# Softmax sums applied once per tile in the first layer, with half of the own tile's sums folded on GpSimd

## The chip, the cores and the metric

The kernel runs on the eight cores of one Trainium2 chip, one program on all of them, each with its own slice of the input. A time is the device time of the slowest core in microseconds. No core talks to another.

## The reference, cut to what matters

Four sequences of 256 tokens and 512 features go through two post-norm layers. Core `2b + half` gives out 128 tokens, its *own tile*; the other 128 tokens of its sequence are the *context tile*, computed for the second layer's keys and values.

```
x = layernorm(x + attn0(x))      # 32 heads of 16, 8 key heads, 4 query heads each; causal
x = layernorm(x + x @ W.T + bias)        # W dequantized: q_scales * (q_vals - 128)
x = layernorm(x + attn1(x))      # 32 heads of 128, 8 key heads, ALiBi on sqrt distance
x = layernorm(x + x @ w)         # w from 64 x 512 int8 codes

# attn0, for each head:
p = softmax(where(causal, q @ k.T / 4, -1e9));  out = p @ v;  then out @ Wo + bo
```

All matrix products keep float32 accuracy: an operand is split into a high and a low part, and three matmuls are made for one.

## The kernel before, in words

Every engine has its own program, written out by hand in order; semaphores tie them together. The first layer's attention works in 16 *units*. Unit `n` is key head `n % 8` of a tile: units 0 to 7 are the own tile (256 keys, two turned *parts* each), units 8 to 15 the context tile (128 keys, one part each). Units 16 to 23 belong to the second layer. A loop over `n` from 0 to 15 stands in each engine's program, and I call one pass of it a round. A unit goes through these steps:

- `scores0` (TensorE, L1183 on): four heads' scores into two PSUM banks, three units ahead of the turns.
- `unit_min` (VectorE, L346): adds the mask, clips, writes the scores to SBUF buffer `n % 4` and takes the row minimum; a call does two heads (a *half*).
- `unit_exp` (ScalarE, L361): exp in place for two heads, each with its row sum by the accumulator, which is read by an instruction of its own.
- `unit_rec` (VectorE, L370) the reciprocal of the sums, and `unit_norm` (GpSimd, L380) the exps times it, in place; for unit 14 VectorE does this itself (L385).
- `unit_turn` (TensorE, L400): four transposes turn a part into a PSUM bank; `part_hi` (ScalarE, L420) and `part_lo` (VectorE, L426) bring it to SBUF as high and low parts.
- `values0` (TensorE): turned part times values, all eight units of a tile summed in one PSUM bank (rows are head dimension by key head, columns query head by token).

A tile's bank is then taken by `out_hi` (L434, ScalarE) and `out_lo` (L442, VectorE) and projected with Wo (`project_out0`), in halves in rounds 10 and 11 for the own tile. Bias and sum (`attn_sum`), the norm (`norm_stats`, `norm_moments`, `norm_rstd` on GpSimd, `norm_apply`), the turn (`turn_x`) and its two parts (`x_turn_hi`, `x_turn_lo`) lead to the dequantized linear layer `linear0`, whose two halves have the last three units' values between them. GpSimd also splits Wo's low parts (`wo0_split_hi`, `wo0_split_lo`) between the norms, adds biases, and splits a quarter of each weight chunk (`split_lo_pool`, L567); VectorE dequantizes WF (`wf_split`, L933) and splits the other quarters (L560). ScalarE makes the WF high parts (`wf_split_hi`), GpSimd three low parts and VectorE one.

All loads are issued by SyncE and ScalarE; the weight chunks have four SBUF slots, and SyncE waits for a chunk's splits before it reuses the slot. `hold` waits for a semaphore ahead of a no-op, so that the next instruction is not taken earlier. Before the first round TensorE runs two `warm_up` matmuls on zeros.

## Time and profile before

| what | value |
|---|---|
| time, median of 3 runs | 197.07 us (195.97, 197.07, 206.78) |
| the profiled execution | 196.13 us |
| its span on the slowest core, core 0 | 194.3 us (cores: 191.7 to 194.3) |
| busy TensorE, VectorE, ScalarE, GpSimd | 174.6, 159.0, 138.3, 108.8 us |
| own tile's units (25 to 48 us) | ScalarE 22.90, TensorE 21.46, VectorE 21.33, GpSimd 21.11 of 23.00 |
| GpSimd's norms of the exps (L383), both layers | 23 instructions, 38.8 us |
| ScalarE's accumulator reads (L366) | 96 instructions, 18.9 us |
| granted TensorE clock from 15 to 170 us, core 0 | 1.00 |

The span runs from the first to the last instruction of a core. Busy times count the work of an engine, not its waits; a reported duration holds some 0.05 to 0.1 us in which the next instruction has already begun, so the distance from one start to the next is the better price. The engines' names in the rows are PE (TensorE), DVE (VectorE), ACT (ScalarE), POOL (GpSimd), SP (SyncE).

### The profile page before, as it was taken

How to read it: one execution, taken by the hardware profiler on the slowest of the kernel's cores; microseconds unless marked ns; L12 is line 12 of the kernel's file. 1: busy time of each engine (PE TensorE's matmuls, PEld its weight loads, DVE VectorE, ACT ScalarE, POOL GpSimd, SP SyncE). 2: the span in 40 equal slices, each digit the busy share in tenths (PEclk: the TensorE clock that was granted, in tenths of full speed). 3: DMA queues.
4: the chain of work that ended last, by engine and by line, in shares of the span. 5: the costliest groups of instructions: out<-in, count | busy, mean ns of one | idle time of the engine just before them, and what ended most of it. 6: DMA issues, size and time to landing. Idle time of an engine off the chain costs nothing. (4 is left out here: it accounts for less than half of the span.)

```text
span 194.3 us, 3330 instructions; the slowest of 8 cores (191.7 to 194.3 us)
## 1 busy us (share of the span) xinstructions
PE 174.6 (90%) x1011; PEld 146.9 (76%) x1011; DVE 159.0 (82%) x416; ACT 138.3 (71%) x370; POOL 108.8 (56%) x84
## 2 busy tenths in 40 slices
PE   7599769999998897999998998999999999989950
PEld 5399658888875784887897987887888788866830
DVE  6365799988899899677699659999898999887373
ACT  6366899999999745455854676997888888973200
POOL 8155598989377743642370307395949394934001
PEclk9979999999999999999999999999999999999995
DMA  5991789999930006375546600847576736000001
GB/s 74 270 349 47 163 226 244 229 317 322 352 150 0 3 0 216 93 226 180 192 189 216 221 0 0 244 192 241 191 263 194 260 150 216 3 2 2 0 0 54
DMA packets 6721, 30.57 MB, mean 157 GB/s; under 512 B 944, under 2 KB 1968, under 8 KB 3760
## 3 DMA queue, kind: packets, MB, share of 16 engines
q1 hardware_dynamic: 6272, 29.90, 47.7%
q10 hardware_dynamic: 432, 0.46, 1.4%
q8 instruction: 8, 0.13, 0.3%
q14 instruction: 9, 0.07, 0.1%
HBM read 27.74 MB, written 0.26 MB: 144 GB/s over the span
## 5 line engine op out<-in xcount | busy, mean ns | idle before, releaser
L383 POOL TENSOR_TENSOR scores_sb<-scores_sb,rowrec 128x1024 f32<-128x1024 f32 (+1 forms) x23 | 38.8, 1687 | 38.6 <-DVE rowrec L373 29.6
L366 ACT ACTIVATE scores_sb<-scores_sb,rowmin 128x256 f32<-128x256 f32 (+1 forms) x96 | 44.6, 472 | 7.8 <-DVE rowmin L356 7.6
L560 DVE TENSOR_TENSOR Wl<-raw,Wh 128x512 fp32r<-128x512 f32 x54 | 48.7, 932 | 0.0
L567 POOL TENSOR_TENSOR Wl<-raw,Wh 128x512 fp32r<-128x512 f32 x26 | 39.0, 1512 | 13.4 <-ACT Wh L553 13.4
L553 ACT ACTIVATE Wh<-raw 128x512 fp32r<-128x512 f32 x80 | 44.8, 626 | 1.9 <-PE bank L1237 1.8
L356 DVE CUSTOM_DVE_ANT_0 scores_sb<-bank,tables 128x256 f32<-128x256 f32 (+1 forms) x96 | 31.8, 374 | 3.1 <-PE bank L1201 1.5
L428 DVE TENSOR_TENSOR PTl<-bank,PTh 128x512 fp32r<-128x512 f32 x40 | 26.7, 683 | 1.1 <-ACT PTh L424 0.9
L416 PE MATMUL bank<-first,scores_sb 128*128 128x128 f32 x160 | 23.1, 275 | 2.6 <-POOL scores_sb L383 2.4
L424 ACT ACTIVATE PTh<-bank 128x512 fp32r<-128x512 f32 x40 | 23.1, 595 | 3.3 <-PE bank L416 3.1
L416 PEld LDWEIGHTS bank<-first,scores_sb 128*128 128x128 f32 x160 | 18.3, 141 | 7.2 <-POOL scores_sb L383 3.8
L366 ACT ACTIVATION_READ_ACCUMULATOR scores_sb<-scores_sb,rowmin 128x1 f32 x96 | 18.9, 197 | 0.0
L461 POOL TENSOR_TENSOR rstd<-vareps,minus_half 128x1 f32<-128x1 f32 x5 | 3.7, 740 | 19.1 <-DVE vareps L1133 13.3
L1143 PE MATMUL bank<-Wh,XTh 128*128 128x512 f32 x32 | 12.9, 405 | 0.1
L1145 PE MATMUL bank<-Wh,XTl 128*128 128x512 f32 x32 | 12.7, 397 | 0.0
L1144 PE MATMUL bank<-Wl,XTh 128*128 128x512 f32 x32 | 12.6, 395 | 0.0
L440 ACT ACTIVATE OTh<-bank 128x512 fp32r<-128x512 f32 x10 | 5.9, 594 | 9.1 <-PE bank L1396 8.3
L1237 PE MATMUL bank<-Wh,OTh 128*128 128x512 f32 x40 | 11.6, 411 | 0.1
L1201 PE MATMUL bank<-stacked 128*128 128x256 f32 x56 | 10.1, 303 | 1.1 <-DMA stacked<-terms_lo 1.1
L1237 PE MATMUL bank<-Wl,OTh 128*128 128x512 f32 x40 | 11.1, 394 | 0.0
L1237 PE MATMUL bank<-Wh,OTl 128*128 128x512 f32 x40 | 10.9, 395 | 0.0
L1143 PE MATMUL bank<-KTh,QTh 128*128 128x256 f32 x32 | 9.5, 297 | 1.5 <-DVE KTl L538 0.8
L445 DVE TENSOR_TENSOR OTl<-bank,OTh 128x512 fp32r<-128x512 f32 x10 | 6.9, 686 | 4.3 <-ACT OTh L440 4.2
(150 smaller groups left out, 422.3 us busy)
## 6 DMA issues: line engine op xcount, KB each, us to landing
raw<-chunks_in SPq DMA_DIRECT2D x20, 1024.0 KB, 5.5
W0raw<-w_in SPq DMA_DIRECT2D x5, 256.0 KB, 7.9
wo<-wo_in SPq DMA_DIRECT2D x1, 1024.0 KB, 9.8
qv<-q_vals_in SPq DMA_DIRECT2D x1, 1024.0 KB, 8.1
qs<-q_scales_in SPq DMA_DIRECT2D x1, 1024.0 KB, 10.3
stacked<-terms_hi SPq DMA_DIRECT2D x4, 192.0 KB, 3.4
scores_sb<-xt_in SPq DMA_DIRECT2D x2, 256.0 KB, 7.4
stacked<-terms_hi SPq DMA_DIRECT2D x4, 128.0 KB, 3.0
```

Of the source, the lines that this page charges most:

```text
L356: last = nc.vector.tensor_tensor_reduce(out=scores_sb[:, i, h, 0:w], in0=score_bank(n, half)[:, (h % 2) * S:(h % 2) * S + w], in1=table, s ...
L366: last = nc.scalar.activation(row, row, ACT.Exp, bias=rowmin[:, i, h:h + 1], scale=-1.0, accum_out=rowsum[:, i, h:h + 1])
L383: nc.gpsimd.tensor_tensor(view, view, scale, ALU.mult).then_inc(norm_done, 1)
L416: last = nc.tensor.transpose(turned_bank(p)[:, h * P:(h + 1) * P], scores_sb[:, n % SBUFS, h, part * P:(part + 1) * P], ident)
L424: nc.scalar.activation(PTh[:, p % PARTS, :], turned_bank(p)[:], ACT.Copy).then_inc(pt_hi, 1)
L428: nc.vector.tensor_tensor(PTl[:, p % PARTS, :], turned_bank(p)[:], PTh[:, p % PARTS, :].bitcast(F32), ALU.subtract).then_inc(pt_lo, 1)
L553: nc.scalar.activation(Wh[s][:, j, :], raw[(c - 2) % SLOTS][:, j, :], ACT.Copy).then_inc(w_hi, 1)
L560: nc.vector.tensor_tensor(Wl[s][:, j, :], raw[(c - 2) % SLOTS][:, j, :], Wh[s][:, j, :].bitcast(F32), ALU.subtract).then_inc(w_lo_dve, 1)
L567: nc.gpsimd.tensor_tensor(Wl[s][:, j, :], raw[(c - 2) % SLOTS][:, j, :], Wh[s][:, j, :].bitcast(F32), ALU.subtract).then_inc(w_lo_pool, 1)
L1143: nc.tensor.matmul(out_ap, lh, rh, start=start, stop=False)
L1145: return nc.tensor.matmul(out_ap, ll, rh, start=False, stop=stop)
L1237: done = nc.tensor.matmul(out_ap, (xh, xh, xl)[kind][:, c, :], (wh, wl, wh)[kind][:, c, :], start=(first and i == 0), stop=(last and i == ...
```

## The change

The exps of the first layer are no longer normalised one by one. The turned exps go into `values0` as they are, and a tile's output bank is multiplied once by the reciprocals of the sums. For that the reciprocals of a tile (128 tokens by 32 heads) are spread over the 16 head dimensions by GpSimd (`spread_recs`), turned by TensorE into bank 3 (`turn_recs`), copied to SBUF by ScalarE (`take_recs`), and VectorE multiplies the bank in place (`scale_out`), ahead of `out_hi`. ScalarE's accumulators give the sums but for heads 2 and 3 of units 0 to 7: those GpSimd folds in four dependent steps from 256 columns to 16 a head (`fold_sums`), and VectorE adds the last 16 for all units at once (`row_recs`).

Moved along with it: the WF high and low parts all go to GpSimd, behind the first spread; the Wo splits stand between the folds; unit 0's turns come ahead of the scores of unit 2; the context tile's scores are 128 columns wide, in one bank per unit, three banks in turn, and report all four heads at once; seven more warm-up matmuls (3 + 4 + 2 for 2); the values of unit 13 come ahead of `turn_x`; the first norm's statistics come a round later, and its moments and apply stand otherwise among VectorE's work; behind the attention `out_lo(1)` and the V0 splits stand behind `norm_moments`, and on GpSimd `norm_rstd` comes ahead of V0's split. A setting of the program shrinks the DMA scratch space.

```diff
@@ -88,7 +87,7 @@
...
 WARM = 10
-WARM_RAMP = 2
+WARM_AT = {1: 4, 2: 2}
 X_PARTS = 2
@@ -255,14 +260,20 @@
...
         def score_bank(n, half):
+            if NKV <= n < FIRST1:
+                return banks[(n - NKV) % 3]
             return banks[(2 * (n % 2) if n < FIRST1 else 0) + half]
+
+        def score_cols(n, h):
+            w = width(n)
+            at = h * P if NKV <= n < FIRST1 else (h % 2) * S
+            return slice(at, at + w)
...
         x_lo, wf_hi, wf_lo = sem("x_lo"), sem("wf_hi"), sem("wf_lo")
-        wf_lo_dve = sem("wf_lo_dve")
         w0_loaded = [sem(f"w0_loaded{i}") for i in range(len(W0_LOADS))]
@@ -348,13 +361,15 @@
...
                 v.wait_ge(pt_full, parts_before(n - SBUFS + 1))
+                if n - SBUFS < NKV:
+                    v.wait_ge(fold_step, 4 * (n - SBUFS) + 1)
             hold(v, scores_ready, 2 * n + half + 1)
...
                 last = nc.vector.tensor_tensor_reduce(
-                    out=scores_sb[:, i, h, 0:w], in0=score_bank(n, half)[:, (h % 2) * S:(h % 2) * S + w], in1=table,
+                    out=scores_sb[:, i, h, 0:w], in0=score_bank(n, half)[:, score_cols(n, h)], in1=table,
                     scale=scale, scalar=CEILING, op0=ALU.add, op1=ALU.min, accum_out=rowmin[:, i, h:h + 1])
@@ -363,8 +378,11 @@
...
                 row = scores_sb[:, i, h, 0:width(n)]
+                total = sums0[:, n // NKV, h, n % NKV:n % NKV + 1] if n < FIRST1 else rowsum[:, i, h:h + 1]
+                if n < NKV and half == 1:
+                    total = None
                 last = nc.scalar.activation(row, row, ACT.Exp, bias=rowmin[:, i, h:h + 1], scale=-1.0,
-                                            accum_out=rowsum[:, i, h:h + 1])
+                                            accum_out=total)
             last.then_inc(exp_done, 1)
@@ -400,14 +418,14 @@
...
             p = parts_before(n) + part
-            if n in NORM_DVE:
-                pe.wait_ge(norm_done_dve, NORM_DVE.index(n) + 1)
+            if n < FIRST1:
+                pe.wait_ge(exp_done, 2 * n + 2)
             else:
-                pe.wait_ge(norm_done, n + 1 - sum(m < n for m in NORM_DVE))
+                pe.wait_ge(norm_done, n - FIRST1 + 1)
                 if n == UNITS - 1:
-                    pe.wait_ge(norm_done_dve, len(NORM_DVE) + 1)
+                    pe.wait_ge(norm_done_dve, 1)
             if p == parts_before(FIRST1) - 1:
-                pe.wait_ge(scores_read, 2 * (FIRST1 - 2) + 1)
+                pe.wait_ge(scores_read, 2 * (FIRST1 - 2) + 2)
             elif p >= len(TURN):
@@ -431,9 +449,63 @@
...
+        def fold_sums(pool, n):
+            i = n % SBUFS
+            if n:
+                pool.wait_ge(fold_step, 4 * n)
+            hold(pool, exp_done, 2 * n + 2)
+            nc.gpsimd.tensor_tensor(fold[:], scores_sb[:, i, 2:GRP, 0:P], scores_sb[:, i, 2:GRP, P:S],
+                                    ALU.add).then_inc(fold_step, 1)
+            for step in range(1, 4):
+                w = P >> step
+                hold(pool, fold_step, 4 * n + step)
+                to = folded[:, :, n, :] if w == P // 8 else fold[:, :, 0:w]
+                nc.gpsimd.tensor_tensor(to, fold[:, :, 0:w], fold[:, :, w:2 * w], ALU.add).then_inc(fold_step, 1)
+
+        def row_recs(v, j):
+            if j == 0:
+                v.wait_ge(exp_done, 2 * NKV)
+                v.wait_ge(fold_step, 4 * NKV)
+                nc.vector.tensor_reduce(sums0[:, 0, 2:GRP], folded[:], mybir.AxisListType.X, ALU.add).then_inc(summed, 1)
+                v.wait_ge(summed, 1)
+            else:
+                v.wait_ge(exp_done, 2 * NKV * (j + 1))
+                v.wait_ge(spread_ready, j)
+            nc.vector.reciprocal(recs0[:], sums0[:, j]).then_inc(recs_ready, 1)
+
+        def spread_recs(pool, j):
+            if j:
+                pool.wait_ge(scaled, j)
+            hold(pool, recs_ready, j + 1)
+            nc.gpsimd.tensor_copy(spread[:], recs0[:].unsqueeze(3).broadcast_to([P, GRP, NKV, HD0])
+                                  ).then_inc(spread_ready, 1)
+
+        def turn_recs(pe, j):
+            pe.wait_ge(spread_ready, j + 1)
+            if j == 0:
+                pe.wait_ge(scores_read, 2 * NKV)
+            else:
+                pe.wait_ge(recs_taken, j)
+            for h in range(GRP):
+                last = nc.tensor.transpose(banks[RB][:, h * P:(h + 1) * P],
+                                           spread[:, h].rearrange("p g d -> p (g d)"), ident)
+            last.then_inc(recs_full, 1)
+
+        def take_recs(act, j):
+            act.wait_ge(recs_full, j + 1)
+            nc.scalar.activation(turned_recs, banks[RB][:], ACT.Copy).then_inc(recs_taken, 1)
+
+        def scale_out(v, j):
+            v.wait_ge(recs_taken, j + 1)
+            v.wait_ge(pv_done, (j + 1) * NKV)
+            nc.vector.tensor_tensor(turn_bank(j)[:], turn_bank(j)[:], turned_recs, ALU.mult).then_inc(scaled, 1)
+
         def out_hi(act, k):
...
-            act.wait_ge(pv_done, (k + 1) * NKV if k < TILES else FIRST1 + k - TILES + 1)
+            if k < TILES:
+                act.wait_ge(scaled, k + 1)
+            else:
+                act.wait_ge(pv_done, FIRST1 + k - TILES + 1)
             if k >= 2:
@@ -581,19 +652,17 @@
...
-        def wf_split_hi(act, i):
-            act.wait_ge(dequantized, i + 1)
-            nc.scalar.activation(Wh[1][:, i, :], qv[:, i, :].bitcast(F32), ACT.Copy).then_inc(wf_hi, 1)
+        def wf_split_hi(pool, i):
+            hold(pool, dequantized, i + 1)
+            nc.gpsimd.tensor_copy(Wh[1][:, i, :], qv[:, i, :].bitcast(F32)).then_inc(wf_hi, 1)
...
-        WO0_HI_AT = {1: 2, 3: 3}
-        WO0_LO_AT = {2: 1, 4: 2, 6: 3}
-
-        T_OUT, T_OUT_LO, T_WO, T_SUM, T_STATS, T_APPLY, T_X1 = 9, 10, 10, 12, 12, 13, 14
+        T_RECS = (NKV, FIRST1 - 2)
+        T_OUT, T_OUT_LO, T_WO, T_SUM, T_APPLY, T_X1 = 9, 10, 10, 12, 14, 14
@@ -689,22 +758,20 @@
...
             wo0_split_hi(pool, 1)
-            unit_norm(pool, 0)
-            wo0_split_lo(pool, 0)
-            for n in range(FIRST1):
-                if n == T_APPLY:
-                    hold(pool, consts_set, 3)
-                    norm_rstd(pool, LN["attn0", 0])
-                if n + 1 < FIRST1 and n + 1 not in NORM_DVE:
-                    unit_norm(pool, n + 1)
-                if n in WO0_HI_AT:
-                    wo0_split_hi(pool, WO0_HI_AT[n])
-                if n in WO0_LO_AT:
-                    wo0_split_lo(pool, WO0_LO_AT[n])
-                if n in WF_HI_AT and WF_HI_AT[n] < KC - 1:
-                    wf_split_lo(pool, WF_HI_AT[n])
-                if n == 7:
-                    add_bias(pool, 0, 0)
+            for n in range(NKV):
+                fold_sums(pool, n)
+                if n in (1, 2):
+                    wo0_split_hi(pool, n + 1)
+                if n in (3, 4, 5, 6):
+                    wo0_split_lo(pool, n - 3)
+            add_bias(pool, 0, 0)
+            spread_recs(pool, 0)
+            for k in range(KC):
+                wf_split_hi(pool, k)
+                wf_split_lo(pool, k)
+            hold(pool, consts_set, 3)
+            norm_rstd(pool, LN["attn0", 0])
+            spread_recs(pool, 1)
             add_bias(pool, 0, 1)
@@ -712,8 +779,8 @@
...
             add_bias(pool, 1, 0)
+            norm_rstd(pool, LN["ffn0", 0])
             chunk_lo("V0")
-            norm_rstd(pool, LN["ffn0", 0])
             chunk_lo("V1")
@@ -793,8 +860,12 @@
...
             unit_exp(act, 1, 0)
+            part_hi(act, 0)
             unit_exp(act, 1, 1)
-            for n in range(FIRST1):
+            part_hi(act, 1)
+            unit_exp(act, 2, 0)
+            unit_exp(act, 2, 1)
+            for n in range(1, FIRST1):
                 parts = list(range(parts_before(n), parts_before(n + 1)))
@@ -805,10 +876,10 @@
...
                 part_hi(act, parts[-1])
+                if n == NKV + 1:
+                    take_recs(act, 0)
                 if n == T_OUT:
                     out_hi(act, 0)
-                if n in WF_HI_AT:
-                    wf_split_hi(act, WF_HI_AT[n])
@@ -822,8 +893,10 @@
...
-            chunk_hi("V0")
+            take_recs(act, 1)
+            chunk_hi("V0", range(2))
             out_hi(act, 1)
+            chunk_hi("V0", range(2, KC))
             chunk_hi("V1", range(3))
@@ -956,26 +1028,29 @@
...
             unit_min(v, 1, 1)
+            part_lo(v, 0)
             unit_min(v, 2, 0)
             for n in range(FIRST1):
+                if n == FIRST1 - 3:
+                    part_lo(v, parts_before(n) - 1)
                 if n + 2 < FIRST1:
                     unit_min(v, n + 2, 1)
-                if n + 1 < FIRST1:
-                    unit_rec(v, n + 1)
-                if n == T_STATS + 1:
+                if n == FIRST1 - 3:
+                    norm_stats(v, LN["attn0", 0])
+                if n == 0:
+                    part_lo(v, 1)
+                if n == T_RECS[0]:
+                    row_recs(v, 0)
+                if n == T_RECS[1]:
+                    row_recs(v, 1)
+                if n == FIRST1 - 3:
                     norm_moments(v, LN["attn0", 0])
-                if n == FIRST1 - 3:
-                    part_lo(v, parts_before(n) - 1)
-                if n + 1 in NORM_DVE:
-                    unit_norm_dve(v, n + 1)
-                if n == FIRST1 - 2:
-                    v.wait_ge(wf_hi, KC)
-                    nc.vector.tensor_tensor(Wl[1][:, KC - 1, :], qv[:, KC - 1, :].bitcast(F32),
-                                            Wh[1][:, KC - 1, :].bitcast(F32), ALU.subtract).then_inc(wf_lo_dve, 1)
                 if n == FIRST1 - 1:
                     x_turn_lo(v, X1_TURN[0])
-                if n and n != FIRST1 - 3:
+                if n > 1 and n != FIRST1 - 3:
                     part_lo(v, parts_before(n) - 1)
+                if n == T_OUT:
+                    scale_out(v, 0)
                 if n == T_OUT_LO:
@@ -986,9 +1061,7 @@
...
                     norm_apply(v, LN["attn0", 0], 0)
-                if n == T_STATS:
-                    norm_stats(v, LN["attn0", 0])
-                for p in range(parts_before(n), parts_before(n + 1) - 1):
+                for p in range(parts_before(n), parts_before(n + 1) - 1) if n else ():
                     part_lo(v, p)
@@ -1015,12 +1088,13 @@
...
             linear_stats(v, 0, 0)
-            chunk_lo("V0", range(2))
-            out_lo(v, 1)
+            scale_out(v, 1)
+            chunk_lo("V0", range(1))
             linear_sum(v, 0, 1)
...
             norm_moments(v, LN["ffn0", 0])
-            chunk_lo("V0", range(2, KC))
+            out_lo(v, 1)
+            chunk_lo("V0", range(1, KC))
             norm_apply(v, LN["ffn0", 0], 0)
@@ -1191,17 +1265,24 @@
...
                         pe.wait_ge(a_read, a_use(f"q{h}") + 1)
-                    elif n >= 2 and h % 2 == 0:
+                    elif 2 <= n < NKV and h % 2 == 0:
                         pe.wait_ge(scores_read, 2 * (n - 2) + half + 1)
-                    scores = score_bank(n, half)[:, (h % 2) * S:(h % 2 + 1) * S]
+                    elif NKV <= n < NKV + 3 and h == 0:
+                        pe.wait_ge(scores_read, 2 * (NKV - 2) + n - NKV + 1)
+                    elif n >= NKV + 3 and h == 0:
+                        pe.wait_ge(scores_read, 2 * (n - 3) + 2)
+                    scores = score_bank(n, half)[:, score_cols(n, h)]
                     if direct:
...
                         last = nc.tensor.matmul(scores, stacked[:, g // 2, 1 + h, cols],
-                                                stacked[:, g // 2, (g % 2) * (GRP + 1)], start=True, stop=True)
-                    if h % 2 == 1:
+                                                stacked[:, g // 2, (g % 2) * (GRP + 1), 0:width(n)], start=True,
+                                                stop=True)
+                    if n < NKV and h % 2 == 1:
                         last.then_inc(scores_ready, 1)
+                    elif h == GRP - 1:
+                        last.then_inc(scores_ready, 2)
@@ -1288,15 +1369,23 @@
...
             scores0(1)
+            warm_up(3)
+            unit_turn(pe, 0, 0)
+            unit_turn(pe, 0, 1)
             scores0(2)
-            warm_up(WARM_RAMP)
             for n in range(FIRST1):
-                unit_turn(pe, n, 0)
+                if n:
+                    unit_turn(pe, n, 0)
+                if n in WARM_AT:
+                    warm_up(WARM_AT[n])
                 if n + 3 < FIRST1:
                     scores0(n + 3)
-                for part in range(1, parts_before(n + 1) - parts_before(n)):
+                for part in range(1, parts_before(n + 1) - parts_before(n)) if n else ():
                     unit_turn(pe, n, part)
+                if n == NKV + 1:
+                    turn_recs(pe, 0)
                 if n == T_X1:
+                    values0(n - 1)
                     turn_x(X1_TURN[0], LN["attn0", 0])
@@ -1304,8 +1393,9 @@
...
                     project_out0(0, half2)
+            turn_recs(pe, 1)
             linear0(0, 0)
-            for n in range(FIRST1 - 3, FIRST1):
+            for n in range(FIRST1 - 2, FIRST1):
                 values0(n)
```

## Rows read from the trace of the kernel before

**Rows 1.** Cores: span from first to last instruction, mean granted TensorE clock.
```profile
core 0: 194.3 us, clock 0.980
...
core 4: 191.7 us, clock 0.989
```

**Rows 2.** Timelines of TensorE on cores 0 and 4: start, us, instructions merged; the first turn_x.
```profile
63.26 0.62 PE L1260 MATMUL bank<-first,X 128*128 128x128 f32 x4
...
60.56 0.62 PE L1260 MATMUL bank<-first,X 128*128 128x128 f32 x4
```

**Rows 3.** Busy us by stretch, core 0: length, engines (instructions), granted clock, DMA, GB/s.
```profile
25.00:48.00 23.00, 21.46 (x137) 18.19 (x136) 21.33 (x93) 22.90 (x82) 21.11 (x15) 1.00 0.96 270
48.00:65.00 17.00, 14.96 (x88) 11.70 (x87) 15.76 (x66) 15.97 (x61) 11.26 (x11) 1.00 0.41 152
```

**Rows 4.** Timeline of ScalarE in the own tile: two exps with reads, a turned part's copy.
```profile
33.62 0.52 ACT L366 ACTIVATE scores_sb<-scores_sb,rowmin 128x256 f32<-128x256 f32 x1
34.02 0.21 ACT L366 ACTIVATION_READ_ACCUMULATOR scores_sb<-scores_sb,rowmin 128x1 f32 x1
34.11 0.52 ACT L366 ACTIVATE scores_sb<-scores_sb,rowmin 128x256 f32<-128x256 f32 x1
...
34.61 0.60 ACT L424 ACTIVATE PTh<-bank 128x512 fp32r<-128x512 f32 x1
35.08 0.52 ACT L366 ACTIVATE scores_sb<-scores_sb,rowmin 128x256 f32<-128x256 f32 x1
```

**Rows 5.** Timeline of VectorE, rounds 8 to 14: start, us, instructions.
```profile
47.28 0.28 DVE L356 CUSTOM_DVE_ANT_0 scores_sb<-bank,tables 128x128 f32<-128x128 f32 x1
...
51.30 0.29 DVE L356 CUSTOM_DVE_ANT_0 scores_sb<-bank,tables 128x128 f32<-128x128 f32 x1
...
51.73 0.69 DVE L936 SCALAR_TENSOR_TENSOR qv<-qv,qs 128x512 f32<-128x512 int32 x1
52.33 0.28 DVE L356 CUSTOM_DVE_ANT_0 scores_sb<-bank,tables 128x128 f32<-128x128 f32 x1
...
52.84 0.66 DVE L428 TENSOR_TENSOR PTl<-bank,PTh 128x512 fp32r<-128x512 f32 x1
53.42 0.68 DVE L445 TENSOR_TENSOR OTl<-bank,OTh 128x512 fp32r<-128x512 f32 x1
...
58.94 0.69 DVE L476 TENSOR_TENSOR Y<-bank,XB 128x512 f32<-128x512 f32 x1
...
62.63 0.54 DVE L467 TENSOR_SCALAR X<-Y,moments,rstd 128x512 f32<-128x512 f32 x1
```

**Rows 6.** Timeline of GpSimd: norms of 1024 and 512 elements, copy, bias add; [wait <- releaser].
```profile
22.72 1.89 POOL L383 TENSOR_TENSOR scores_sb<-scores_sb,rowrec 128x1024 f32<-128x1024 f32 x1 [1.96 <-DVE rowrec L373]
...
29.89 0.61 POOL L576 CAST Wh<-wo 128x512 fp32r<-128x512 f32 x1
...
45.55 1.04 POOL L383 TENSOR_TENSOR scores_sb<-scores_sb,rowrec 128x512 f32<-128x512 f32 x1
46.55 1.30 POOL L500 TENSOR_TENSOR XB<-X,bias_b 128x512 f32<-128x512 f32 x1
```

**Rows 7.** Timelines of VectorE (first two) and GpSimd behind the attention.
```profile
68.07 2.38 DVE L560 TENSOR_TENSOR Wl<-raw,Wh 128x512 fp32r<-128x512 f32 x2
...
72.12 0.15 DVE L457 TENSOR_SCALAR vareps<-moments 128x1 f32<-128x1 f32 x1
...
68.30 1.60 POOL L567 TENSOR_TENSOR Wl<-raw,Wh 128x512 fp32r<-128x512 f32 x1 [1.07 <-ACT Wh L553]
72.42 0.87 POOL L461 TENSOR_TENSOR rstd<-vareps,minus_half 128x1 f32<-128x1 f32 x1 [2.52 <-DVE vareps L457]
```

**Rows 8.** Timeline of TensorE: the linear's two halves around the last values, then turn_x.
```profile
65.20 0.72 PE L1237 MATMUL bank<-Wh,X1h 128*128 128x256 f32 x4
...
68.82 0.65 PE L1237 MATMUL bank<-Wh,X1h 128*128 128x256 f32 x4
...
73.79 0.76 PE L1260 MATMUL bank<-first,X 128*128 128x128 f32 x4 [0.58 <-DVE X L467]
```

25 lines of the change are left out of this document (15 added, 10 removed).

## The prediction

> **What bounds the kernel now.** I read the spans by core first. Core 0 is the slowest, at 194.3 us, and core 4 takes 191.7 [rows 1]. Then I looked for the place where they part. The first layer norm's result is turned on TensorE at 63.26 on core 0 and at 60.56 on core 4 [rows 2]; from there core 0 needs 131.0 us to its end and core 4 needs 131.1. So what is lost or won ahead of that turn reaches the end one for one, and everything behind it keeps its length as long as its own order is kept. The change lies between 20 and 76 us; that is where the sum has to be made.
>
> The busy times by stretch come next [rows 3]. From 25 to 48 us, the eight units of the core's own tile, ScalarE is busy 22.90 of 23.00 us, with TensorE at 21.46, VectorE at 21.33 and GpSimd at 21.11: ScalarE sets the pace, three others follow close. From 48 to 65 us, the eight units of the context tile, VectorE (15.76 of 17) and ScalarE (15.97) share the load. ScalarE's timeline says what a unit costs [rows 4]: an exp is followed after 0.40 us by the read of its accumulator, the next exp comes 0.09 later, and the copy of a turned part takes 0.47. Four exps with reads and two copies make 1.96 + 0.95, about 2.92 us a unit.
>
> **The change part by part, own tile.** Dropping the accumulator of two heads in each of eight units saves 2 x 0.09 = 0.19 us a unit on ScalarE; the normalisation leaves the way from the exps to the turns. The new pace is about 2.74 us. VectorE needs about 2.6 (21.33 over eight units [rows 3], less the reciprocals) and TensorE about 2.7 (21.46 over eight), so no more than that is to be had. Eight units give 1.5, so VectorE reaches the second half of unit 10 at about 45.8 instead of 47.28 [rows 5]: **-1.5**. The seven more warm-up matmuls stand where TensorE waits for scores_read and pt_lo, and cost nothing; if that cover went, they would cost 7 x 0.24 = 1.7 us once (from 65.20 to 68.82 stand twelve matmuls of half the width and nine of full width, 0.24 each [rows 8]). The turns of unit 0, moved ahead of the scores of unit 2, need only the values' low part, done before.
>
> **GpSimd's new work.** A two-input operation of 512 elements takes 1.30 us, one with a spread operand 1.04, and 1.89 for 1024 elements [rows 6]. The last two give a fixed part of 0.19. With it the full two-input slope is (1.30 - 0.19)/512 = 2.17 ns, and the four fold steps of 256, 128, 64 and 32 elements cost 0.74 + 0.47 + 0.33 + 0.26 = 1.80 us. Each of the last three waits for the one before. The trace has no wait of GpSimd on itself; its wait for VectorE's vareps lasts from 72.27 to 72.42, 0.15 us [rows 7]. With nothing for a self-wait the fold is 1.8, with 0.15 it is 2.25, and with 0.3, were the join slower, 2.7. I take 2.2, near the one row there is. GpSimd then has 8 x 2.2 + 2 x 0.6 + 4 x 1.25 = 23.8 us to do, from about 22.2 (the first normalisation begins at 22.72, less reciprocal, wake-ups and accumulator reads), with 0.6 idle for unit 1's exps: the last fold ends at 46.6. Every 0.1 us on a fold moves that by some 0.6, as the folds stand back to back from unit 2.
>
> For a longer add than any row has, the Trainium skill (GPSIMD Engine Reference, Performance versus the Vector engine) gives 4497 ns for 2048 elements. Drawn through that figure and the 1.30 of rows 6 the fixed part would be 0.23 and a fold 0.1 us dearer, an estimate; the sum would come out at 196.9 instead of 196.3. No run here shows an add of that length.
>
> **Rounds 8 to 10.** VectorE now waits in round 8 for all folds ahead of the one reduction and reciprocal. Its min ends at 46.2, the wait takes 0.4. The reduction and the reciprocal are not in the trace as such: no less than 0.2, no more than 0.7 (a 512-element operation is 0.60), I take 0.5. Queued behind are the last low part, the mins of unit 11 and the first dequantization. Pitches are 0.43 for half a unit's mins, 0.60 for a dequantization, 0.58 for a low part [rows 5]. The dequantization reads two SBUF operands, and such operations stand still while GpSimd runs one: two splits that take 0.60 each alone took 2.38 together beside a GpSimd split at 68.30 [rows 7]. GpSimd runs the bias add and the spread of the reciprocals then (0.61 as a plain copy, 1.04 as a spread operand [rows 6]; 0.8 taken), which costs 0.3. So unit 11's second mins end at 49.5. Now a chain no engine can shorten: exps of that half 0.8, part copy 0.48, take_recs 0.48, scale_out 0.7 on VectorE, which sits idle for about 1.2 us of it as it has already issued the wait, ending at 52.05. The mins, the dequantization, the mins and the low part that used to run beside ScalarE's copy stand behind it: 0.43 + 0.60 + 0.43 + 0.58, then the output's low part 0.68, done at 54.85. Before, it was done at 54.10 [rows 5]. So this stretch gives back 2.25 and the balance is **+0.75**. On ScalarE out_hi waits for the scale and unit 12's exps are behind it; VectorE is later anyway.
>
> **To the first linear.** The projection's first half begins when that low part is there, now at 54.9. The scores of unit 14 are half as wide, which gives 0.3; the attention sum comes at 59.25, against 58.94 [rows 5]. VectorE, fully queued, arrives at the same time, since the GpSimd splits of WF hold one dequantization up by about 0.3. The four WF copies leave ScalarE (4 x 0.5) but it now waits for VectorE; GpSimd's 4 x 1.9 us of WF work is done by 60, ahead of the norm's rstd. After the sum come mins 0.43, low part 0.6, mins 0.43, statistics 0.6, moments 0.35, a reciprocal and a low part 0.75; the apply starts at 63.05 against 62.63. The normalisation of unit 14 (0.6) and one WF split on VectorE are gone, but the unit-13 low part has moved ahead. Behind it the apply, the turn and the copy take 1.7; before, TensorE's last turn also waited for GpSimd's norm of unit 15, which is gone. The linear starts at 64.75 against 65.20 [rows 8]: **-0.45**. The second turned reciprocals (a spread of 0.8 and a turn of 0.4 after rstd) end ahead of that copy.
>
> Values of unit 13 now run in the wait for the apply, 0.7 less between the linear's halves: the last values end at 67.67 against 68.82, **-1.15**.
>
> **The collision behind it.** From the last values: linear half 1.45, sum, statistics, aggregate, vareps 1.4; so vareps ends 2.85 after them. In the new order out_lo (0.6) and two V0 splits (0.6 each) stand between vareps and apply, and GpSimd's V0 split comes right behind its rstd, about 0.8 after vareps. By the row pair at 68 us it takes the port after VectorE's first split and holds the second for 1.25. The apply begins 3.05 after vareps, its first half ends 0.4 later: the turn is 6.3 after the last values, against 73.79 - 68.82 = 4.97 [rows 8]. TensorE's projection covers only the first 4.4 of it. **+1.33.**
>
> The sum is +0.2. The profiled execution took 196.13 us, 1.8 of it outside the span, so the forecast is **196.3**. That execution lies 0.9 below the median of 197.07, so against the median it reads as a gain that I don't claim. SP's queue gets no other transfers, and its loads behind 76 us follow the same splits.
>
> **The rivals.** *A, the ScalarE time arrives.* The folds cost 1.9 or less, so VectorE never waits for them, and the V0 split does not hold up the apply, or it runs beside it. Then 0.4 + 0.3 + 1.33 fall away, and with a scale wait shorter by 0.8: -2.6, **193.5**. For it: ScalarE's 22.90 of 23 us and the wait of TensorE for GpSimd's norms are both relieved. Against it: the row pair at 68 us, and the queue order round the scale. *B, the folds take over.* A self-wait costs 0.3 or more and a fold 2.8; the last ends at 50.2, VectorE sits 4 us in front of row_recs with its mins and low parts behind it, and TensorE and ScalarE run dry: 3.6 more, **199.9**. It decides from 2.2 us a fold on, and makes a measured loss from 2.85. For it: GpSimd has no slack at 2.2. Against it: no row of GpSimd shows a wake above 0.15. *C, nothing of the own-tile gain,* because TensorE and VectorE at 21.4 of 23 us already limit the pace, with the rest as summed: +1.5 less the 0.4 of the wait for the folds, **197.4**.
>
> **How the numbers follow.** Forecast 0.40, A 0.30, B 0.15, C 0.15. Two per cent, 3.9 us, is about what a measurement of this kernel can tell from no change. A with its bounds (a reduction at 0.2, a spread at 0.6, mins that close up) passes it in somewhat over a third of its cases: faster 0.12. B passes it in most of its cases, and a fold at 2.5 beside the other ends of the bounds just about: slower 0.11. The rest, 0.77, is no change. The range reaches from A with the cheap ends, 192.7, to a fold of 2.65, 199.3; the forecast's own range is 194.9 to 197.9.
>
> **What would show it.** Right: ScalarE's unit at 2.74 us; GpSimd's last fold near 46.6 and VectorE waiting for it by under 1 us; VectorE idle over 1 us in front of scale_out; a VectorE V0 split stretched to 1.8 beside GpSimd's, and TensorE waiting about 2 us for the apply near 74. Wrong: folds over 2.6 or under 1.9 a unit; the output's low part done well ahead of 54; the turn for the second layer's values before 72.5 or after 76; a granted clock below 1.0 in the own tile.

## Result, and the profile after

The changed kernel takes **200.49 us** (median of four, 200.18 to 201.19) against a median of 197.20 for the kernel before on the same chip (195.97, 197.07, 197.33, 206.78): ratio **1.0237** (95% interval 1.0187 to 1.0287), so slower, by about 2%. The forecast was 196.3, the range 192.7 to 199.3: missed on the slow side. Ratios here and below leave out executions in which one die ran at a lower clock, so they are not quotients of these medians, and of `e8`, whose profiled execution was such a one, I read the four cores that kept a clock of 0.98. The profiled execution after took 200.19 us, 1.021 times the 196.13 before; its spans, beside [rows 1]:

```profile
core 0: 197.1 us, clock 0.972
...
core 5: 198.4 us, clock 0.973
```

Cores begin their first exp up to 3 us apart and that differs from run to run in every kernel, so I compare distances on one core. Core 0, whose rows stand ahead of the prediction, comes first. VectorE after, as [rows 5] (start, us, instruction, in brackets the idle before it and its releaser; L469 is the reduction of the folds, L474 the reciprocal, L501 the scaling):

```profile
46.19 0.28 DVE L371 CUSTOM_DVE_ANT_0 scores_sb<-bank,tables 128x128 f32<-128x128 f32 x1
...
46.60 0.41 DVE L469 TENSOR_REDUCE sums<-folded 128x16 f32<-128x256 f32 x1
47.05 0.35 DVE L474 RECIPROCAL recs<-sums 128x32 f32<-128x32 f32 x1
...
51.31 0.70 DVE L501 TENSOR_TENSOR bank<-bank,spread 128x512 f32<-128x512 f32 x1 [1.31 <-ACT spread L496]
...
53.96 0.68 DVE L517 TENSOR_TENSOR OTl<-bank,OTh 128x512 fp32r<-128x512 f32 x1
...
59.46 0.69 DVE L548 TENSOR_TENSOR Y<-bank,XB 128x512 f32<-128x512 f32 x1
...
63.89 0.54 DVE L539 TENSOR_SCALAR X<-Y,moments,rstd 128x512 f32<-128x512 f32 x1
```

TensorE after, as [rows 2, 8], carried on to the second tile's linear step, which began at 81.58 before:

```profile
54.10 0.50 PE L1303 MATMUL bank<-PTl,Vzh 128*128 128x512 f32 x1 [1.67 <-DVE PTl L446]
...
64.48 0.66 PE L1341 MATMUL bank<-first,X 128*128 128x128 f32 x4
...
65.92 0.71 PE L1318 MATMUL bank<-Wh,X1h 128*128 128x256 f32 x4
...
68.82 0.64 PE L1318 MATMUL bank<-Wh,X1h 128*128 128x256 f32 x4
...
75.04 0.76 PE L1341 MATMUL bank<-first,X 128*128 128x128 f32 x4 [1.41 <-DVE X L539]
...
76.58 1.84 PE L1318 MATMUL bank<-Wh,XTh 128*128 128x512 f32 x4 [0.78 <-ACT XTh L586]
...
84.22 0.64 PE L1318 MATMUL bank<-Wh,X1h 128*128 128x256 f32 x4
```

The same events, before and after, give the loss of core 0:

| stretch, core 0 | before | after | change | predicted |
|---|---|---|---|---|
| first exp (19.92, 18.96) to the min of unit 10's second half | 27.36 | 27.23 | -0.13 | -1.5 |
| to the output's first low part | 6.14 | 7.77 | +1.63 | +2.25 |
| to the first linear | 11.78 | 11.96 | +0.18 | -1.2 |
| to the linear's second half | 3.62 | 2.90 | -0.72 | -0.7 |
| to the turn for the second layer's values | 4.97 | 6.22 | +1.25 | +1.33 |
| to those values | 1.54 | 1.54 | 0 | 0 |
| to the second tile's linear step | 6.25 | 7.64 | +1.39 | 0 |
| sum | 61.66 | 65.26 | **+3.60** | +0.2 |

From there to the end it is 112.9 us, 112.7 before. The last row is the clock. Windows of core 0 from the values to the linear step (stretch, length, busy PE, PEld, DVE, ACT, POOL, granted clock, DMA share, GB/s), before and then after:

```profile
75.33:81.58 6.25, 6.25 (x28) 4.92 (x29) 4.84 (x10) 3.13 (x6) 3.96 (x4) 1.00 0.40 148
```
```profile
76.58:84.22 7.64, 7.64 (x29) 6.11 (x29) 4.82 (x10) 3.12 (x6) 4.69 (x4) 0.78 0.46 140
```

The same work, TensorE busy throughout both times, at a mean granted clock of 1.00 and of 0.78: part of it ran at the 1.2 GHz level. Seven of eight cores show it. In three cores (1, 3 and 5) the clock fell earlier too, in the projection behind TensorE's wait of 1.68 us: from its first half to the residual's sum 6.0 to 6.3 us, 4.72 in the other five. Core 5, the slowest, has both. Its row for that stretch after:

```profile
54.76:60.98 6.22, 6.22 (x26) 5.07 (x27) 4.15 (x21) 3.90 (x17) 3.07 (x5) 0.74 0.00 0
```

### The profile page after: what moved, and what is told of

Its sections match the earlier page's. It is cut to its first block and busy times, and to the rows that moved or that the text cites. A ratio compares the mean times of both kernels' runs of the same rounds, so it can differ in the third digit from the quotient of the medians.

```text
span 198.4 us, 3388 instructions; the slowest of 8 cores (195.3 to 198.4 us)
## 1 busy us (share of the span) xinstructions
PE 177.9 (90%) x1026; PEld 149.1 (75%) x1026; DVE 157.7 (80%) x403; ACT 137.0 (69%) x352; POOL 104.4 (53%) x108
## 5 line engine op out<-in xcount | busy, mean ns | idle before, releaser
L384 ACT ACTIVATE scores_sb<-scores_sb,rowmin 128x256 f32<-128x256 f32 (+1 forms) x96 | 43.6, 465 | 10.2 <-DVE rowmin L371 9.5
L401 POOL TENSOR_TENSOR scores_sb<-scores_sb,rowrec 128x1024 f32<-128x1024 f32 (+1 forms) x8 | 16.1, 2007 | 30.6 <-DVE rowrec L391 21.7
L446 DVE TENSOR_TENSOR PTl<-bank,PTh 128x512 fp32r<-128x512 f32 x40 | 26.7, 682 | 1.2 <-ACT PTh L442 1.0
L434 PEld LDWEIGHTS bank<-first,scores_sb 128*128 128x128 f32 x160 | 18.9, 143 | 4.1 <-issue 1.3
L384 ACT ACTIVATION_READ_ACCUMULATOR scores_sb<-scores_sb,rowmin 128x1 f32 x80 | 15.1, 189 | 0.0
L1318 PE MATMUL bank<-Wh,OTh 128*128 128x512 f32 x40 | 12.6, 438 | 0.3 <-ACT OTh L512 0.2
L1296 PE MATMUL bank<-PTh,Vzh 128*128 128x512 f32 x24 | 10.5, 439 | 0.8 <-ACT PTh L442 0.8
L1279 PE MATMUL bank<-stacked 128*128 128x128 f32 (+1 forms) x56 | 9.1, 289 | 1.7 <-DMA stacked<-terms_lo 1.7
```

The costliest lines, as they stand in the source:

```text
L384: last = nc.scalar.activation(row, row, ACT.Exp, bias=rowmin[:, i, h:h + 1], scale=-1.0, accum_out=total)
L434: last = nc.tensor.transpose(turned_bank(p)[:, h * P:(h + 1) * P], scores_sb[:, n % SBUFS, h, part * P:(part + 1) * P], ident)
L446: nc.vector.tensor_tensor(PTl[:, p % PARTS, :], turned_bank(p)[:], PTh[:, p % PARTS, :].bitcast(F32), ALU.subtract).then_inc(pt_lo, 1)
L1318: done = nc.tensor.matmul(out_ap, (xh, xh, xl)[kind][:, c, :], (wh, wl, wh)[kind][:, c, :], start=(first and i == 0), stop=(last and i == ...
```

## The experiments

The stretches of the profiled executions carry the argument. The totals hold also what the clock does behind them: from the second tile's linear step to the end, `e1` to `e4` took 112.7 to 116.0 us on their cores, the other kernels 112.6 to 113.0.

**Own tile: what holds the round.** The stretch from the first exp to unit 10's min has these medians over eight cores: 27.66 us before, 27.70 after.

*No folds* (`e1`; all sums by ScalarE's accumulator, the division per tile kept):

```diff
-                if n < NKV and half == 1:
-                    total = None
...
-                fold_sums(pool, n)
```

> The changed kernel without GpSimd's folds: all four heads' sums come from ScalarE's accumulator again, the one division per tile stays. ScalarE's work of a unit goes back from 2.74 to 2.93 us or so. Theory 1 (the own tile is paced by TensorE waiting for the stacked operands and by the lock-step of scores and exps, so ScalarE's shorter unit is not collected): from the first exp to VectorE's round 8 stays within 0.3 us of the changed kernel's 27.9 us on core 5, and the time within 0.5 us of 200.5. Theory 2 (ScalarE still sets the pace and the folds bought something): that stretch grows by 1 to 1.5 us and the time to 201.5 to 202. Theory 3 (the folds cost through the pair of engines' shared access or through the wait for them): the stretch or the time shrinks by 0.5 us or more.

27.84 us, ratio 1.0211 (1.0130 to 1.0292). Folding on GpSimd or not makes 0.14 us of that stretch in this kernel: theory 1's result, not yet its reason. The loss without folds is nearly the whole loss, so most of it belongs to the rest of the change.

*Scores ahead of the turn* (`e6`):

```diff
+                if 1 < n and n + 3 < FIRST1:
+                    scores0(n + 3)
...
-                if n + 3 < FIRST1:
+                if n < 2:
```

> The changed kernel with TensorE's scores of unit n+3 put ahead of the turn of unit n's first half in rounds 2 and up. Order theory (VectorE waits 0.3 to 0.9 us a round for scores that stand behind a turn which waits for ScalarE's exps; with them ahead the round is ScalarE's 2.70 us or less): from the first exp to VectorE's round 8 falls from 27.7 by 0.7 to 1.2 us, the time to about 199.5. Rival (TensorE is busy without a gap, 2.70 us a round, and the order inside a round changes nothing): the stretch stays at 27.5 to 27.9 us, the time within 0.4 us of 200.5.

27.63 us, ratio 1.0237 (1.0138 to 1.0337). On the six cores whose clock held (27.3 to 27.7; the other two fell to the lower clock early in the own tile and took 29.6 and 29.7) VectorE's waits for scores shrink, to 1.4 us in all on core 1 where 3.6 stood, and the stretch stays. My order theory is refuted; the rival, that TensorE holds the round, is left.

*TensorE made shorter* (`e8` with the folds, `e9` without; the high exps' product with the values' low part left out in the own tile):

```diff
-                    nc.tensor.matmul(turn_bank(j)[:], Vzl[...], PTh[...], start=False, stop=False)
+                    if j:
+                        nc.tensor.matmul(turn_bank(j)[:], Vzl[...], PTh[...], start=False, stop=False)
```

> The changed kernel with TensorE's products of the high exps with the low part of the values left out in the own tile (two 0.23 us products a unit; the output lacks that small term, the kernel is for its timing alone). TensorE theory (with the folds ScalarE needs only 2.70 to 2.74 us a unit, and TensorE, busy for 19.93 of 20.20 us, is what then holds the round near 2.88): the round falls to 2.70 to 2.75, and the stretch from the first exp to VectorE's round 8 from 27.7 to 26.6 to 27.0 us, 0.7 to 1.1 less. Rival (the round is held by a cycle of waits from ScalarE over TensorE to VectorE, or by ScalarE): the stretch stays at 27.4 to 27.8. A fall of the granted clock, if the shorter rounds bring one, shows in the rows and would hide either.

> The same products left out (the output lacks that term, the kernel is for its timing alone), and all four sums by ScalarE's accumulator, without folds. TensorE theory: ScalarE's 2.93 us a unit is now the bound, so the stretch from the first exp to VectorE's round 8 stays at 27.6 to 27.9 us, and the difference to the kernel with folds and the same products left out is 0.8 to 1.2 us: that is what the folds are worth where TensorE has room. Rival: both stand within 0.3 us of each other.

The five rounds from the scores of unit 5 to those of unit 10 tell it best, in windows with the columns as above: before, after, `e1` (all core 0), then `e8` and `e9` (core 4).

```profile
30.96:45.63 14.67, 14.66 (x93) 12.26 (x92) 13.81 (x56) 14.67 (x54) 13.73 (x10) 1.00 1.00 283
```
```profile
30.14:44.27 14.13, 13.93 (x92) 12.05 (x90) 12.15 (x51) 13.77 (x43) 12.08 (x21) 1.00 0.98 272
```
```profile
31.56:45.89 14.33, 14.20 (x92) 12.07 (x91) 12.49 (x52) 14.23 (x53) 0.95 (x1) 1.00 1.00 330
```
```profile
31.62:44.62 13.00, 12.39 (x83) 10.01 (x81) 11.93 (x52) 13.00 (x45) 10.96 (x21) 1.00 1.02 312
```
```profile
31.15:44.98 13.83, 12.44 (x82) 10.09 (x81) 12.38 (x52) 13.83 (x51) 1.27 (x1) 1.00 1.01 320
```

The first number behind the length is TensorE's, the fourth ScalarE's. Before, the rows of both are full: 14.66 and 14.67 of 14.67. After, ScalarE has 0.36 us to spare and TensorE 0.20. With two products a unit less, ScalarE is full again in both kernels, and the folds are worth 0.83 us in five rounds, against 0.20 with TensorE's products in place. So TensorE's products lie on the path that holds the round, close behind ScalarE.

That they fill it alone is not shown, as a full row can hold short waits. From one unit's scores to the next the five rounds after take 2.68, 3.00, 2.76, 3.00 and 2.68 us. In three of them TensorE's second turn begins 0.14 to 0.16 us behind the end of a low part on VectorE, as the trace shows for one short and one long round (core 0, TensorE and VectorE):

```profile
35.83 0.72 PE L1279 MATMUL bank<-stacked 128*128 128x256 f32 x4
36.38 0.61 PE L434 MATMUL bank<-first,scores_sb 128*128 128x128 f32 x4
...
38.54 0.69 DVE L446 TENSOR_TENSOR PTl<-bank,PTh 128x512 fp32r<-128x512 f32 x1
...
38.59 0.64 PE L1279 MATMUL bank<-stacked 128*128 128x128 f32 x4
39.37 0.63 PE L434 MATMUL bank<-first,scores_sb 128*128 128x128 f32 x4
```

From the scores to that turn it is 0.55 us in the first and 0.78 in the second, 0.48 where nothing waits. No run removes this wait alone.

Over the whole stretch the pair stands at 26.6 us (median of the four cores of `e8`) and 27.19. For `e8` that is as expected. `e9` was expected unchanged at 27.6 to 27.9 and gained 0.65, 0.50 of it in these five rounds (14.33 to 13.83), so TensorE's products cost time beside ScalarE's four sums too; the difference of the pair, expected at 0.8 to 1.2, is 0.57. Ratios 1.0157 (1.0083 to 1.0232) and 1.0222 (1.0146 to 1.0297).

*Warm-up products* (`e2` drops the six of rounds 1 and 2; `e10` puts all six into round 1):

```diff
-WARM_AT = {1: 4, 2: 2}
+WARM_AT = {}          # e2;  {1: 6} in e10
```

> The changed kernel without the four and two warm-up products in rounds 1 and 2 of the own tile. Theory 1 (warm-ups of round 2 delay the scores of unit 5, which VectorE then waits for): from the first exp to VectorE's round 8 falls by about 0.4 to 0.6 us, the time to about 200. Theory 2 (TensorE's wait of 1.4 to 1.7 us for the stacked operands then lies behind less work, and the granted clock falls to the 1.2 GHz level): the stretch grows by 0.5 to 1.5 us and the clock of 24 to 32 us is under 0.9.

> The changed kernel with all six warm-up products in round 1, ahead of TensorE's wait for the stacked operands, none in round 2. If the two products of round 2 lie on TensorE's path (it is busy 19.93 of 20.20 us there): the stretch from the first exp to VectorE's round 8 falls from 27.7 by 0.3 to 0.6 us, with the granted clock of the own tile still 1.00. Rival (the first rounds are held by the operands' transfer, and the products lie in that wait): no change, 27.5 to 27.9 us. If the clock falls instead, as without any warm-up products: 28.5 us or more in several cores.

In TensorE's timeline after, core 0, two products (L1251) stand right ahead of unit 5's scores, behind the wait for the operands of unit 4:

```profile
26.72 0.74 PE L1279 MATMUL bank<-stacked 128*128 128x256 f32 x4 [0.95 <-DMA stacked<-terms_lo]
...
29.60 0.71 PE L1251 MATMUL bank<-OTh 128*128 128x512 f32 x2
30.14 0.64 PE L1279 MATMUL bank<-stacked 128*128 128x256 f32 x4
```

`e10` has unit 5's scores 10.66 us behind the first exp on core 0, 11.18 with the two in round 2. By unit 10's scores 0.30 of these 0.52 us are left; the median of the stretch is 27.26, 0.44 less. Its total did not follow (ratio 1.0230, 1.0192 to 1.0268), as five cores had the clock fall behind the wait of 1.68 us. `e2` lost: 27.16 on core 0, whose clock held, but 28.4 to 30.5 on the other seven; core 3 from 28 to 32 us:

```profile
28.00:32.00 4.00, 4.00 (x15) 3.31 (x15) 2.67 (x10) 2.62 (x8) 3.28 (x9) 0.50 0.96 226
```

All of it at the 1.2 GHz level, behind a wait of 2.78 us for unit 4's operands. Theory 2 was right on seven cores, and the products of round 1 earn their place. Theory 1 is left open: core 0 lies 0.54 us under the changed kernel's median, but only 0.07 under its core 0. Ratio 1.0242 (1.0101 to 1.0383).

**Rounds 8 to 10: VectorE in order** (`e4`):

```diff
                 if n > 1 and n != FIRST1 - 3:
                     part_lo(v, parts_before(n) - 1)
-                if n == T_OUT:
-                    scale_out(v, 0)
...
                 if n in WF_AT:
                     wf_split(WF_AT[n])
+                if n == T_OUT:
+                    scale_out(v, 0)
```

> The changed kernel with VectorE's scaling of the output by the reciprocals moved behind the minimum of round 10 and a cast of weights. Theory 1 (VectorE stands idle 1.31 us ahead of the scaling, in order, with that work ready behind it): the idle is gone or under 0.3 us, the stretch from round 8's minimum to the output's first low part shrinks from 7.8 us by 0.8 to 1.0, TensorE's idle of 1.68 us ahead of the next product shrinks by as much, the cores whose clock fell at the first projection keep it, and the time falls by 0.8 to 1.5 us. Rival (the same path is set by what comes behind, the weights and the turned probabilities): the low part moves, the sums of the first residual do not, and the time stays within 0.3 us of 200.5.

VectorE and then TensorE of `e4`, core 0:

```profile
50.62 0.69 DVE L501 TENSOR_TENSOR bank<-bank,spread 128x512 f32<-128x512 f32 x1
...
52.24 0.68 DVE L517 TENSOR_TENSOR OTl<-bank,OTh 128x512 fp32r<-128x512 f32 x1
```
```profile
52.38 0.49 PE L1303 MATMUL bank<-PTl,Vzh 128*128 128x512 f32 x1 [0.97 <-DVE PTl L446]
```

No idle ahead of the scaling; the low part comes 7.07 us behind the min instead of 7.77, TensorE waits 0.97 instead of 1.67, and no core's clock fell in the projection (4.73 in all eight). Ratio 1.0103 (1.0061 to 1.0145): theory 1. The low part gained slightly less than the 0.8 to 1.0 us expected, because the cast now ahead of the scaling took 1.25 us beside GpSimd's split, not 0.69.

**The second layer's first weights** (`e5` holds GpSimd's split until the apply is done; `e7` puts VectorE's apply first and, by `pool_pieces` 0 for V0, gives VectorE GpSimd's share):

```diff
             norm_rstd(pool, LN["ffn0", 0])
+            hold(pool, normed, LN["ffn0", 0] + 1)        # e5
             chunk_lo("V0")
...
+            norm_apply(v, LN["ffn0", 0], 0)               # e7
             chunk_lo("V0", range(1, KC))
-            norm_apply(v, LN["ffn0", 0], 0)
```

> The changed kernel with GpSimd held, ahead of its low part of the second layer's value weights, until VectorE's apply of the feed-forward norm is done: the two 2.37 us parts on VectorE then run without GpSimd beside them. Contention theory (the 2.37 us are 1.2 us of work stretched by the two engines' shared access to the memory): each of VectorE's two parts is 1.2 to 1.3 us, the apply starts 1.5 to 2.2 us earlier, the stretch from the last projection to the turn of the second layer's values falls from 4.46 to 3.0 to 3.5 us; TensorE then waits behind the turn for GpSimd's part, 1.3 us, so the stretch from the turn to the values grows by 0.5 to 1.5; the time falls by 0 to 1.2 us. Rival (the parts are that long alone): they stay at 2.3 us, and the time rises by 1 to 1.5 us because GpSimd's part starts later.

> The changed kernel with VectorE's apply of the feed-forward norm put ahead of its share of the low part of the second layer's value weights, and GpSimd's share of that low part given to VectorE. Theory (the apply is late because it stands in order behind two parts that GpSimd's access stretches to 2.37 us each): the stretch from the last projection to the turn falls from 4.46 to about 2.0 to 3.0 us, set by the norm's own chain; the values then wait for VectorE's four parts of about 0.6 us, so the stretch from the turn to the values grows to 2 to 3 us; no wait of TensorE's is over 1 us long and the clock of the values stays 1.00, the stretch from the values to the linear step 6.3 us; the time falls by 1.4 to 2.7 us. Rival (the values' low part is now the last to come and the sum is what it was): time within 0.5 us of 200.5.

The pair in question after (VectorE's two splits, GpSimd's one beside them, core 0), then in `e5`:

```profile
72.28 2.37 DVE L631 TENSOR_TENSOR Wl<-raw,Wh 128x512 fp32r<-128x512 f32 x2
...
72.44 1.67 POOL L638 TENSOR_TENSOR Wl<-raw,Wh 128x512 fp32r<-128x512 f32 x1
```
```profile
72.04 1.28 DVE L631 TENSOR_TENSOR Wl<-raw,Wh 128x512 fp32r<-128x512 f32 x2
```

"x2" is the pair, so 2.37 us for both, not for each, as the expectation had it: two of 0.64 alone. The delay was GpSimd's split, and taking it away brings the turn 1.09 us nearer (4.46 to 3.37 behind the projection). TensorE of `e5` then:

```profile
73.71 0.76 PE L1342 MATMUL bank<-first,X 128*128 128x128 f32 x4 [0.32 <-DVE X L539]
75.80 1.16 PE L1319 MATMUL bank<-Wh,XTh 128*128 128x512 f32 x4 [1.33 <-POOL Wl L638]
```

The values wait 1.33 us for GpSimd, 0.55 more in all, and the clock of the values holds in seven cores: from the projection to the linear step 11.6 us, 13.65 after, 11.32 before. The total, at 1.0200 (1.0101 to 1.0299), does not show it: four cores had the earlier fall. The Trainium skill (SBUF — State Buffer, Who interferes with whom) says that a VectorE instruction with two SBUF inputs contends with a GpSimd instruction that reads SBUF; 2.37 against 1.28 us agrees. In `e7` the turn came 1.58 us nearer (2.89), but VectorE's weights and the turn's low part were then late: TensorE waited 1.04 and 0.79 us, and the stretch from the values to the linear step was 7.93 at a clock of 1.00. From the projection to the linear step that is 12.46 us: 1.19 less than after, but less than the 1.39 that the clock costs there. So the rival was right that the values' low part is now the last to come: without the clock the stretch would be no shorter. The total, 1.0200 (1.0086 to 1.0314), decides nothing: seven cores had the earlier fall.

**The clock** (`e3`):

```diff
             project_out0(1)
+            warm_up(6)
             turn_x(X2_TURN[0], LN["ffn0", 0])
+            warm_up(3)
             values1(0)
```

> The changed kernel with six warm-up products on TensorE between the last projection of the first layer and the turn of the second layer's values, and three ahead of the values: TensorE's wait of 1.41 us for VectorE's apply is filled. Clock theory (the 1.39 us by which the stretch from the second layer's first values to the next linear step grew, 6.25 to 7.64 us, is the clock at the 1.2 GHz level): granted clock 1.00 in that stretch, which is back at about 6.3 us, and the time falls by 1.0 to 1.4 us to about 199.2. Rival (the stretch grew because its operands come later, not because of the clock): the stretch stays at 7.4 to 7.7 us with the clock at 1.00, and the time at 200.5 or, with the products in the way, up to 0.5 us more.

Core 5 from the values to the linear step:

```profile
76.25:82.51 6.26, 6.26 (x29) 4.89 (x29) 4.84 (x10) 3.13 (x6) 3.98 (x4) 1.00 0.60 170
```

6.23 to 6.26 us in six cores, 6.5 in two, where 7.64 stood: the 1.39 us are the clock, which falls behind TensorE's two waits (1.41 and 0.78 us) and mostly holds with both filled. Ratio 1.0129 (1.0036 to 1.0221).

**Can the division per tile be had for nothing?** `c1` joins `e4`, `e6` and `e7`; `c2` joins `e4` and `e5`. `c3` reorders more, `c4` again, and `c5` is `c4` with the six warm-up products in round 1. The core of `c4`:

```diff
-WF_AT = {8: 0, 9: 1, 10: 2, 11: 3}
+WF_AT = {8: (0,), 10: (1, 2), 11: (3,)}
...
+                if n == NKV:                # TensorE, behind values0(n - 1); ScalarE takes them
+                    turn_recs(pe, 0)        # in round 9 between its two halves' exps
...
-            chunk_lo("V0", range(1, KC))
+            chunk_lo("V0", range(1, 3))
             norm_apply(v, LN["ffn0", 0], 0)
-            chunk_lo("V1", range(1))
+            chunk_lo("V0", range(3, KC))
+            chunk_lo("V1", range(2))
             attn_sum(v, 1)
-            chunk_lo("V1", range(1, 2))
             x_turn_lo(v, X2_TURN[0])
-            norm_stats(v, LN["attn0", 1])
             chunk_lo("V1", range(2, KC))
+            norm_stats(v, LN["attn0", 1])
             norm_moments(v, LN["attn0", 1])
-            chunk_lo("Q0")
             norm_apply(v, LN["attn0", 1], 1)
+            chunk_lo("Q0")
```

All of V0's low part is VectorE's there.

> The scaling later, the scores first and the apply first, all three in one kernel. If their gains are of separate stretches they add: the time of the changed kernel less 0.7 (scaling later), less what the scores and the apply give by themselves, so 196.5 to 198.5. If the clock falls elsewhere instead, as a chain that is shorter waits earlier, the sum of the three is not reached and the time is 198.5 to 200.

> The scaling moved behind the minimum and a cast, and GpSimd held off the low part of the second layer's value weights until the apply is done. The two gains are of separate stretches (0.70 us before the output's low part, 2.05 us from the last projection of the first layer to the second layer's linear step): 200.5 less 2.7 is 197.8, with the granted clock of the values at 1.00 in every core. Rival (a clock that falls elsewhere, or the later chain): 198.5 to 199.5.

> A try at the better version: the changed kernel with the casts of the first feed-forward weights put behind the output's low part (round 9's moved to round 10, round 10's to round 11), the reciprocals turned on TensorE at the end of round 8 and taken by ScalarE between the exps of round 9, and the low part of the second layer's value weights all on VectorE, three pieces ahead of the apply and the fourth behind it, the turn's low part and the statistics ahead of the next weights. If VectorE's order is what costs in both places: 7.8 us from round 8's minimum to the output's low part become 6.3 to 6.8, and the 13.65 us from the last projection to the linear step become 11.0 to 11.6; the time 196.5 to 197.5, at or just under the kernel before. Rival (the moved casts come too late for the first linear step, or the values wait for VectorE's fourth piece): 198 to 199.

> The reordered kernel once more, with both casts that were moved split over rounds 10 and 11 (two and one), two pieces of the next value weights' low part ahead of the first residual's sum, the third behind the turn's low part, and the second tile's apply ahead of the query weights. If order alone is the cause: from the first half of the projection to the residual's sum 4.7 to 4.9 us again (5.26 in the reordered kernel), from the second layer's values to its linear step 6.3 to 6.7 (7.18), and the time 195.5 to 196.7, at or under the kernel before. If the division per tile costs by itself: 197.5 to 198.5.

> The kernel of the line before with all six warm-up products in round 1. If those products count in the own tile: 0.3 to 0.6 us less than that kernel. If not: the same within 0.3 us; if the clock falls in the own tile: 0.8 us or more above it.

Medians over eight cores, in us:

| kernel | min of unit 10 to the low part | values to linear step | ratio (95%) |
|---|---|---|---|
| before | 6.15 | 6.25 | 1 |
| after | 7.77 | 7.64 | 1.0237 (1.0187 to 1.0287) |
| `c1` | 7.06 | 7.93 | 1.0103 (1.0052 to 1.0154) |
| `c2` | 7.07 | 6.13 (7.65 in three cores) | 1.0092 (1.0036 to 1.0148) |
| `c3` | 6.03 | 7.18 | 1.0063 (1.0014 to 1.0113) |
| `c4` | 6.02 | 6.60 | 1.0018 (0.9982 to 1.0053) |
| `c5` | 6.03 | 6.60 | 0.9982 (0.9943 to 1.0022) |

`c2` and `c3` came out as or a little above what was expected, though `c2` lost the clock of the values in three cores and `c3` took 12.1 us from the projection to the linear step instead of 11.0 to 11.6. `c1` reached only its second case, and not for the reason given there: the clock held in all eight cores, and its ratio is that of `e4` alone. With the division and all its operations in place, `c4` is level with the kernel before, so the order of the other work and its share among the engines, not the division, cost the time. `c5` takes 26.98 us for the stretch of the own tile against 27.60 in `c4`: the products of round 2 count, as expected. It is some 2.5% under the changed kernel by the two ratios and stands level with the kernel before, as its interval holds 1; I have no version that beats both beyond doubt. TensorE of `c5`, core 0, where 1.41 us stood:

```profile
70.71 0.76 PE L1341 MATMUL bank<-first,X 128*128 128x128 f32 x4 [0.33 <-DVE X L539]
72.25 1.17 PE L1318 MATMUL bank<-Wh,XTh 128*128 128x512 f32 x4 [0.78 <-DVE Wl L631]
```

## Why the prediction was wrong, step by step

**Own tile, -1.5 predicted, -0.13 measured: the step that failed first.** It took ScalarE's shorter unit for the new pace and let TensorE's 2.7 us a unit, from its 21.46 us over the window of [rows 3], fit inside. The rounds came down to 2.83 us (14.13 over five), not 2.74: 0.41 of the missing 1.37 in those five. Rounds of 2.68 bear out the 2.7 as TensorE's work; what the text left out is what TensorE waits for in order, in the rounds of 3.00. `e8` shows that its products lie on the path, and the part of the waits is read from the trace. The "free" warm-up products cost 0.52 at unit 5's scores: the text gave their price if uncovered as 0.24 each, and the cover failed for two of the seven. A third part is read from the trace and was not tried: VectorE's min of unit 10's first half begins 0.89 us behind the start of its scores (0.61 before), as TensorE now reports four heads at once. These make 1.2 of 1.37. Rival C, at 0.15, said that TensorE and VectorE limit the pace; it was right on this step, and short on the total.

**GpSimd's folds: right.** Predicted 2.2 us a unit, last end 46.6, which is 26.7 behind the first exp of the rows before. On core 0:

```profile
43.64 0.74 POOL L457 TENSOR_TENSOR fold<-scores_sb 128x256 f32<-128x256 f32 x1
44.52 0.92 POOL L463 TENSOR_TENSOR fold<-fold 128x128 f32<-128x128 f32 x2
45.59 0.25 POOL L463 TENSOR_TENSOR folded<-fold 128x32 f32<-128x32 f32 x1
45.80 1.29 POOL L572 TENSOR_TENSOR XB<-X,bias_b 128x512 f32<-128x512 f32 x1
```

From the first step to the next instruction 2.16 us, and 0.14 between the first step's end and the second's start: the self-wait taken as 0.15. It ended at 45.84, 26.9 behind the first exp, and VectorE did not wait at the reduction, so the 0.4 us summed for that were not spent. The fold by the Trainium skill's figure (GPSIMD Engine Reference, Performance versus the Vector engine), an estimate 0.1 us dearer, is not borne out by the 2.16.

**Rounds 8 to 10, +2.25 predicted, +1.63 measured: right mechanism, size off** by that unspent wait of 0.4 and by 0.3 for a dequantization held up by GpSimd, which met an idle GpSimd in round 8 and took 0.60 (48.29 to 48.89). Reduction and reciprocal went the other way: 0.72 in pitch (46.60 to 47.32, where the next begins), not 0.5. The idle of VectorE in front of the scaling, 1.2 predicted, is 1.31.

**To the first linear, -1.2 predicted, +0.18 measured: missed.** Three sizes were wrong together, and they make up the 1.38. The sum did not come 0.4 nearer to the low part (5.50 us, 5.52 before): the narrower scores, credited with 0.3, take TensorE 0.48 us to its next product (56.57 to 57.05) instead of 0.55. From the sum to the apply it took 4.43 us, 3.69 before and 3.80 forecast: VectorE waited 0.17 for scores, the statistics took 0.72 and not 0.6, and the reciprocal with unit 13's low part 1.09 and not 0.75. From apply to linear it took 2.03, not 1.70: 0.59 to the turn, 0.70 to the copy, 0.74 to the linear. No run brought this gain back: `c4` and `c5` have 11.97 and 11.96 us here, and make up for it elsewhere. And what nobody had priced: TensorE's wait grew to 1.68 us, behind which three of eight cores lost 1.3 to 1.6 us to the clock.

**Values of unit 13, -0.7 predicted, -0.72 measured; the collision, +1.33 predicted, +1.25 measured.** Both right, by the mechanism they named, and `e5` shows the second one.

**The clock at the second layer's values, nothing predicted, +1.39 measured.** The text listed a granted clock below 1.0 as a sign of error in the own tile alone. It foresaw TensorE waiting for the apply near 74 and charged it the wait, not what the engine does after it. Had all other terms been exact, the forecast would still have been 1.4 short. No case of the range had a lower clock either; 200.49 less 1.39 is 199.1, an estimate just inside it.
